# Attention stage: where the second pair of row-score products stands in a two-step TensorE cycle

## The diff under test

In a cycle that starts at step m, the order was: row scores of m, scores of m and m+1, a turned shift if due, row scores of m+1, a turned output if due, value products of m-2 and of m-1. Now the row scores of m+1, with the turned output behind them, stand between the value products of m-2 and those of m-1. The amount of work and all waits stay as they were.

```diff
-                        rows_ahead(m + 1)
-                        if m + 1 in turn_at and not skipped(n, "out", m + 1):
-                            j, behind = turn_at[m + 1]
-                            wait_ring(n, "out", m + 1)
-                            turn_out(n - 1 if behind else n, j, bank("out", m + 1))
-                        for before in (m - LAG, m - LAG + 1):
+                        for at, before in enumerate((m - LAG, m - LAG + 1)):
+                            if at == 1:
+                                rows_ahead(m + 1)
+                                if m + 1 in turn_at and not skipped(n, "out", m + 1):
+                                    j, behind = turn_at[m + 1]
+                                    wait_ring(n, "out", m + 1)
+                                    turn_out(n - 1 if behind else n, j, bank("out", m + 1))
                             if before >= 0:
                                 products(n, i, before)
                             elif not is_first(n):
```

## The program it belongs to

```python
x = x + attn(layernorm(x))                 # the stage that the change touches
def attn(x):                               # x: 1 x 2048 x 512, f32
    q, k, v = split_heads(x @ w_project.T) # 16 heads, 32 columns each
    att = q @ k.T / sqrt(32)
    att = where(causal, -1e9, att)
    out = softmax(att, axis=-1) @ v
    return join_heads(out) @ w_out.T
```

## Where the time went without the edit

| what | before |
|---|---|
| median time | 3158.77 us |
| profiled execution: its time, its span | 3161.64 us, 3159.9 us |
| TensorE matmuls busy (PE) | 3021.4 us, 96% of the span |
| weight loads of TensorE busy (PEld) | 2390.8 us, 76% |
| VectorE, ScalarE, GpSimd busy | 65%, 50%, 27% |
| attention loop, from the span's start | about 172 to 757 us |
| row-score matmuls in it (L831) | 596 |
| score matmuls (L846), value-product passes (L862) | 640, 1280 |

### One profiled run, no edit

How to read it: one execution, slowest core, us unless ns; L and a number is a source line. 1 busy time by engine, 2 the same in 40 slices (tenths; PEclk the granted TensorE clock), 3 DMA queues, 4 the chain that set the end, 5 groups by cost and what they waited for, 6 DMA issues and landing times. The chain is left out here.

```text
span 3159.9 us, 62360 instructions
## 1 busy us (share of the span) xinstructions
PE 3021.4 (96%) x15600; PEld 2390.8 (76%) x15603; DVE 2065.7 (65%) x3863; ACT 1581.1 (50%) x2084; POOL 865.6 (27%) x773
## 2 busy tenths in 40 slices
PE   8999999999899999999999969988999999999998
PEld 6755555555688899999999954435888999999997
DVE  5466666663677566666666658997775666666665
ACT  3245444544411455666656647744124566556564
POOL 0010111000011333333333323442113434433333
PEclk9999999999999999999999989998999999999999
DMA  6422112220311577767776550013116777777774
GB/s 201 129 58 42 42 41 51 57 82 1 128 37 56 139 180 173 174 167 172 185 180 167 124 151 14 27 67 129 42 49 171 180 181 177 176 178 175 170 172 82
DMA packets 140045, 373.49 MB, mean 118 GB/s; under 512 B 21920, under 2 KB 24736, under 8 KB 136352
## 3 DMA queue, kind: packets, MB, share of 16 engines
q1 hardware_dynamic: 87776, 245.58, 24.8%
q0 software_dynamic: 52160, 126.61, 21.4%
HBM read 274.84 MB, written 97.29 MB: 118 GB/s over the span
## 5 line engine op out<-in xcount | busy, mean ns | idle before, releaser
L1996 DVE TENSOR_TENSOR first_lo<-first_raw,first_hi x228 | 553.0, 2425 | 96.3 <-ACT first_hi L1934 96.3
L1934 ACT ACTIVATE first_hi<-first_raw x228 | 461.4, 2024 | 23.2 <-DVE first_lo L1996 8.1
L726 ACT ACTIVATE b_probs<-b_p_cols 128x1024 f32<-128x1024 f32 (+1 forms) x320 | 269.2, 893 | 290.8 <-PE b_p_cols L846 289.7
L1989 DVE TENSOR_TENSOR g_hidden<-g_gate,g_p_up 128x352 f32<-128x352 f32 x230 | 119.9, 521 | 449.6 <-PE g_p_up L2063 449.4
L1945 ACT ACTIVATE g_y<-g_p_y,first_rows_in 128x512 f32<-128x512 f32 x230 | 158.1, 688 | 342.4 <-PE g_p_y L2079 342.4
L2061 PE MATMUL g_p_gate<-first_hi,first_rows_hi 128*128 (+1 forms) x920 | 316.3, 344 | 6.1 <-DVEq L2012 4.4
L759 DVE TENSOR_REDUCE b_part_max<-b_p_ring 128x1 f32<-128x512 f32 x362 | 232.5, 686 | 122.5 <-PE b_p_ring L831 120.8
L1881 POOL DMA_INDIRECT mixed_rows<-g_y,first_ids_out x118 | 187.1, 1585 | 451.8 <-ACT g_y L1945 340.6
L2062 PE MATMUL g_p_gate<-first_lo,first_rows_hi 128*128 (+1 forms) x920 | 298.2, 324 | 0.0
L2063 PE MATMUL g_p_gate<-first_hi,first_rows_lo 128*128 (+1 forms) x920 | 297.1, 323 | 0.0
L1881 POOL DMA_INDIRECT out_dram<-g_y,first_ids_out x112 | 180.0, 1607 | 425.3 <-ACT g_y L1945 314.2
(11 more groups left out here) (383 smaller groups left out, 6466.1 us busy)
## 6 DMA issues: line engine op xcount, KB each, us to landing
first_raw<-in_expert_weights_dram SPq DMA_DIRECT2D x248, 544.0 KB, 4.7
qk_hi<-a_hi SPq DMA_DIRECT2D x32, 256.0 KB, 2.6
qk_lo<-a_lo SPq DMA_DIRECT2D x32, 256.0 KB, 3.0
xn_rows<-f_xn SPq DMA_DIRECT2D x8, 1024.0 KB, 8.1
b_q_stack<-qk_hi SPq DMA_DIRECT2D x28, 256.0 KB
b_k_stack<-qk_hi SPq DMA_DIRECT2D x28, 256.0 KB
first_raw<-in_expert_weights_dram SPq DMA_DIRECT2D x2, 2176.0 KB, 8.7
resid<-in_x_dram SPq DMA_DIRECT2D x4, 1024.0 KB, 12.1
```

The source lines that it names most:

```text
L726: act.activation(probs[:, q, :, 0:w], p_cols[:, m % NCOL, :, 0:w], ACT.Exp, scale=SCALE).then_inc(probs_ready, 1)
L1934: act.activation(hi[:, bass.ds(place, PIECE)], raw[:, bass.ds(source, PIECE)], ACT.Copy).then_inc(split_hi_ready, 1)
L1996: v.tensor_tensor(lo[:, bass.ds(place, PIECE)], raw[:, bass.ds(source, PIECE)], hi[:, bass.ds(place, PIECE)].bitcast(F32), ALU.subtract).t ...
```

## Measured

Change in run time: +1.2%.

| | before | after |
|---|---|---|
| median time, 4 runs each | 3159.79 us (3155.71 to 3167.95) | 3200.11 us (3197.4 to 3205.89) |
| ratio after / before | | 1.0124, 95% interval 1.011 to 1.0139 |
| profiled execution: span | 3159.9 us | 3204.2 us |
| first and last value product start (PE L862) | 181.5, 756.6 us | 181.5, 802.7 us |

The kernel became 40.3 us slower. In the profiled executions the value products end 46.1 us later (802.7 against 756.6), and the span is 44.3 us longer, so the whole loss arises in the attention loop.

What follows compares the result with a forecast made beforehand. The prediction took TensorE to bound the attention loop and summed 3159 + 54 us for exposed loads - 10 us for fewer VectorE waits to about 3203 us, range 3168 to 3226.

Steps and rivals of the forecast that it cites:

- TensorE bounds the loop: Attention loop: TensorE's matmuls are busy 573.19 of 585 us, VectorE 374 and ScalarE 290, so TensorE's stream decides.
- Loads do not overlap where the kind of matmul changes: TensorE, between row scores and value products: loads wait for the matmul ahead; two such changes each way per cycle, not one.
- The price of a break: TensorE, each added break in the value products: one row-score load and one product load exposed, 0.33 to 0.39 us.
- 149 pairs: Moved row-score/value-product pairs in the attention loop, taken as a quarter of 596 row-score matmuls; 49 to 58 us more.
- 0.14 to 0.20 and 0.19 us: Load times in the price: product load 136 ns (first group took 200 ns), row-score load 189 ns.
- About 10 us come back: Row-score ring: evenly spread row scores give VectorE time to release it; about 10 us less, most waits lying under matmuls.
- The sum: Whole kernel: 3159 us before, plus 54 for exposed loads, minus 10 for fewer VectorE waits, about 3203 us.
- The strongest way to the other side: Attention loop: product loads get ahead, half the VectorE waits were real, about 3129 us; faster by over 0.5% got 0.07.
- 60.3 us of waits on VectorE: Row-score loads on TensorE before the change: idle time put down to VectorE, 36.5 + 23.8 us, much under running matmuls.

## Afterwards

### Why the prediction was right

The kernel became slower because each cycle of TensorE now passes twice, instead of once, between matmuls that fill the whole array and value products that run in two column halves. At each such border the load of the next stationary operand does not overlap the matmul before it. In a cycle with 512 columns everywhere this cost 0.35 us (4.27 against 3.92 us). With value products that fill the whole array, the same change of order cost 5.0 us in all (3124.72 against 3119.73 us) instead of 40.3 us, 9.3 us instead of 46.1 us from the first value product to the last, and such cycles took 3.56 and 3.59 us. That edit also halved the number of product loads. The mechanism was forecast rightly; that the sum came within 3 us of the measured time was partly luck, as two misses of about 10 us cancelled in it.

- *TensorE bounds the loop.* Borne out: VectorE's, ScalarE's and GpSimd's busy times in the loop stayed the same, and the loop grew with TensorE's stream.
- *Loads do not overlap where the kind of matmul changes.* Borne out, and made sharper: the prediction left open what makes the kind. It is whether the matmuls work in column halves or on the whole array, since products in f32 over the whole array let the next load start 0.59 us before they end (574.37 against 574.96), and products in halves only 0.07 us (611.27 against 611.34, ends as the profile models them). The Trainium skill says (TensorEngine Tiling (Array Packing), Key Properties) that changing the tiling mode drains TensorE. The trace agrees, with 0.35 us for a second passage there and back in the widest cycles.
- *The price of a break, 0.33 to 0.39 us, times 149 pairs is 49 to 58 us.* The price fits the widest cycles, 0.35 us, made of 0.15 us at the products and 0.20 us at the row scores; the prediction had added 0.14 to 0.20 and 0.19 us. As an average it was too high: with VectorE's reductions cut short the two orders lay 44.8 us apart, 0.30 us for each pair, and from the first value product to the last the profiled executions lay 46.1 us apart without that cut and 44.3 us with it. Which cycles pay less than the widest was not taken apart.
- *About 10 us come back, because evenly spread row scores wait less for VectorE.* Not shown. If the new order had removed such waits, cutting VectorE's reductions to 64 columns would gain less in it than in the old order. By the ratios of the times it gained about 8 us against 16 us, with intervals that overlap; from the first value product to the last, in one profiled execution of each, it gained 12.9 us against 11.1 us. So no run shows that anything came back.
- *The sum, 3159 + 54 - 10 = 3203 us.* Measured were 3200.11 us. The price came out at 44 to 46 us where 54 us stood, and the 10 us taken back were not found; these two misses nearly cancel. A price of 44.8 us with no return would give 3205 us, a little more than was measured.
- *The strongest way to the other side, 3129 us: loads that overlap across the new breaks, and half of 60.3 us of waits on VectorE being real.* The loads did not overlap. Of the 60.3 us of idle time named after VectorE, about 16 us of the kernel's time went when VectorE's reductions were cut short.

### What to carry to other kernels

Keep matmuls that fill half of TensorE's columns together: each passage to whole-array matmuls and back left loads uncovered here, for 0.30 us on average and 0.35 us in the widest cycles. Spreading work evenly for a follower (here VectorE) pays only for waits that this follower really causes; cut its work short in an experiment before counting the waits that bear its name. A loss of this kind shows as more busy matmul time with the same matmuls, so compare the length of one whole cycle rather than busy shares.

### What the runs showed that was not expected

- Idle time before a weight load named after VectorE was mostly not VectorE's. With wide reductions of 225 ns instead of 686 ns, the 156.2 us under its name in the kernel after became 66.5 us, and almost all of the rest reappeared as issue (48.2 us became 131.5 us); the kernel's time moved by only about 8 us by the ratios, 12.9 us from the first value product to the last.
- The kernel before already pays at its one break: with products over the whole array it fell by 44.2 us (from 3163.95 us, measured beside it, to 3119.73 us), 44.2 / 160 = 0.28 us for each cycle. That kernel left out the probabilities of one head and had half as many product loads, so this is an estimate of the price and not a gain to be had.
- Exposed loads counted as busy matmuls: the same 2670 matmuls were busy for 619.61 us instead of 573.19 us, and the share of TensorE in the span stayed at 96%.
